# TensorE's score of the next head moved from the head of a step to its end, in a gated cross-attention and FFN kernel

## The chip, the cores and the metric

One core of one Trainium2 chip. The metric is the device time of one execution in microseconds (us); the median of three runs stands for a kernel.

## The reference

32 batches of 256 tokens of width 512. First a gated attention, with 16 heads of width 32, rotary positions, a padding mask and a causal mask; then a gated FFN with a hidden width of 1536:

```python
q, k, v = layernorm(x) @ Wq.T, ctx @ Wk.T, ctx @ Wv.T       # 16 heads of 32
scores = rope(q) @ rope(k).T / sqrt(32)                     # masked: padding and causal
x = x + tanh(g_xattn) * (softmax(scores) @ v @ Wo.T + bo)
h = silu(layernorm(x) @ w_gate.T) * (layernorm(x) @ w_up.T)
x = x + tanh(g_ffn) * (h @ w_down.T)
```

All is float32 at the interface. The kernel splits each operand of a projection into a rounded part and a rest (`_hi`, `_lo`) and multiplies hi by hi, hi by lo and lo by hi.

## The kernel before, in words

Two phases follow each other: attention for all 32 batches, then the FFN for all of them. The change touches the first alone. It is software-pipelined by hand: every engine walks through `body(b)` for b = -2 to 32, each of them 16 steps (s = 0 to 15), one step for each head, and all waits are semaphores against constants. In step s of body(b) TensorE (line 946) does, in this order:

- the score of head s+1 (`score`, line 895: two matmuls, lines 905 and 906, into one of two PSUM banks; it waits until the mask of the head two before it has emptied the bank, and at heads 0 and 8 until the stacks of q and k have landed),
- the turning of the probabilities of head s-2 (`transpose_probs`, line 909: three transposes, line 921, into the single bank `probt_ps`; it waits for that head's exponentials and for the copy that empties the bank of head s-3),
- in steps 3, 7, 11 and 15 the products of four heads with v (`products`, line 924),
- one quarter of a projection: q of batch b+1 in steps 0 to 3, v of b+1 in 4 to 7, o of b-1 in 8 to 11, k of b+2 in 12 to 15 (lines 816 and 838). In steps 4 and 6 the transposes of x (`transpose_x`, line 863) follow it; they wait for their PSUM bank, which in step 6 is the one that ScalarE empties with `copy_v` (line 498).

VectorE's step s (line 738) begins with `mask_scores` of head s (line 643: it adds the mask, takes the row's extreme, and writes `prob`). Then come, as the step has it: the copy of the turned probabilities of one head in four (line 659), the scaling of an output group (line 675), the inverse of the row sums (line 667), the rotary products that read a projection's bank (lines 605 to 621, q's in steps 3 and 5, k's in steps 15 and 0; q's wait until GpSimd has split k), the rounding of the context (`round_ctx`, line 623, step 8, after v has been projected), the scan of an FFN weight piece ahead of the mask of step 9 (line 692, bodies 0 to 23), the residual and so on. ScalarE's step s (line 535) is the copy of the turned probabilities of head s-2 (three heads in four, line 478), then the exponentials of head s (line 463), and in some steps a rounding or a copy behind them, `copy_v` in steps 6 and 8.

GpSimd (line 428) walks a list without steps: normalise x, then the rotary sums and the hi/lo splits of k (two halves), of q (two halves), between them two splits of the output, then the residual's bias (`residual`, line 414), the split of the context. The hi part of k (line 409) overwrites what the DMAs read that stack the keys, so it waits until all of those of the batch before have landed:

```python
for half in range(2):
    pool.wait_ge(stacked[name][half], b.count(16 * STACK_DMAS, 0))      # lines 406 to 409
pool.wait_ge(rope_added[name], b.count(4, 2 * u + 1))
nc.gpsimd.tensor_copy(t_hi[name][:, :, u, :], rope_sum[:, u, :, :])
```

SyncE issues all DMAs (line 343), in order. `stack_half` (line 306) writes the second half of a batch's keys and queries (heads 8 to 15) into the stacks when the batch before has scored its last head:

```python
sp.wait_ge(rope_split[name], b.count(2, 2))                             # line 310
sp.wait_ge(scored, (b + -1).count(H, HALF_HEADS * (half + 1)))          # line 312
```

Behind the twelve DMAs of that half, six for k and six for q, SyncE's queue has the residual's load, a weight piece, the first half's stacks, the loads of x and of the mask, the store of x2 and the load of the context.

Of the kernel before, what the change touches and what calls it, by code (L numbers as in the profile page):

```python
# [102 lines left out]
def attention_phase(nc, x, ctx_t, mask, g_xattn, wq_t, wk_t, wv_t, wo_t, bo, cos, sin, causal, ident, w_ffn, x2_dram, passage):  # L103
# [4 lines left out]
    with ExitStack() as ctx:  # L108
# [134 lines left out]
        def bank_of(what, b, half):  # L243
            return proj_ps[use_of(what, b, half) % len(proj_ps)]
# [555 lines left out]
        def _(pe):  # L800
            def wait_for_bank(what, b, half):

                former = former_use(what, b, half)
                if former is None:
                    return
                what, b, half = former
                if what in "qk":
                    pe.wait_ge(rope_read[what], b.count(2, half + 1))
                elif what == "v":
                    pe.wait_ge(v_copied, b.count(TT, half + 1))  # L810
                elif what == "o":
                    pe.wait_ge(x2_ready, b.count(TT, half + 1))
                else:
                    pe.wait_ge(x_split, b.count(2, half + 1))

            def project_across(name, b, u, tile):

                if not b.exists:
                    return
                if tile == 0:  # L820
                    if name == "k":
                        pe.wait_ge(weight_split, 1)
                        pe.wait_ge(ctx_split, b.count(1, 1))
                    else:
                        pe.wait_ge(weight_split, 2)
                        pe.wait_ge(x_split, b.count(2, 2))
                    wait_for_bank(name, b, u)
                hi, lo = {"q": (xnt_hi, xnt_lo), "k": (ctx_hi, ctx_lo)}[name]
                cols = slice((2 * u + tile) * P, (2 * u + tile + 1) * P)
                steps = [(wt, mv, k) for k in range(KT)  # L830
                         for wt, mv in ((w_hi[name], hi), (w_hi[name], lo), (w_lo[name], hi))]
                for i, (wt, mv, k) in enumerate(steps):
                    last = nc.tensor.matmul(bank_of(name, b, u)[:, tile * S:(tile + 1) * S], wt[:, k, cols], mv[:, k, :],
                                            start=(i == 0), stop=(i == len(steps) - 1))
                if tile == 1:
                    last.then_inc(projected[name], 1)
# [26 lines left out]
            def transpose_x(b, u):  # L863
                if not b.exists:
                    return
                pe.wait_ge(xn_ready, b.count(TT, TT))
                wait_for_bank("x", b, u)
                for k in range(2):
                    for t in range(TT):
                        at = (k * TT + t) * P  # L870
                        last = nc.tensor.transpose(bank_of("x", b, u)[:, at:at + P], x_raw[:, t, (2 * u + k) * P:(2 * u + k + 1) * P],
                                                   identity[:, :])
                last.then_inc(x_transposed, 1)

            def transpose_opening_x(u):

                pe.wait_ge(passage.xn_ready, TT)

                pe.wait_ge(masked, H * B)
                pe.wait_ge(wide_flag, 1)  # L880
                for k in range(2):
                    for t in range(TT):
                        at = (k * TT + t) * P
                        last = nc.tensor.transpose(score_ps[u][:, at:at + P], xn_opening[:, t, (2 * u + k) * P:(2 * u + k + 1) * P],
                                                   identity[:, :])
                last.then_inc(passage.x_transposed, 1)

            def count_wide():
                pe.wait_ge(ones_ready, 1)
                pe.wait_ge(wide_marked, 1)  # L890

                pe.wait_ge(masked, H * B)
                nc.tensor.matmul(score_ps[0][0:1, 0:1], weight_max[:, :], ones[:, :], start=True, stop=True).then_inc(wide_counted, 1)

            def score(b, h):
                if not b.exists:
                    return
                if h % (H // 2) == 0:
                    u = h // (H // 2)
                    pe.wait_ge(stacked["k"][u], b.count(16 * STACK_DMAS, 16 * STACK_DMAS))  # L900
                    pe.wait_ge(stacked["q"][u], b.count(16 * STACK_DMAS, 16 * STACK_DMAS))

                pe.wait_ge(masked, b.count(H, h - 1))
                bank = score_ps[h % 2]
                nc.tensor.matmul(bank[:, P:3 * P], stack["q"][:, h, P:2 * P], stack["k"][:, h, :], start=True, stop=True)
                nc.tensor.matmul(bank[:, 0:P], stack["q"][:, h, 0:P], stack["k"][:, h, 0:P],  # L906
                                 start=True, stop=True).then_inc(scored, 1)

            def transpose_probs(b, h):

                if not b.exists:
                    return

                last_b, last_h = b.head(h - 1)
                if dve_copies(last_h):
                    pe.wait_ge(probt_copied_dve, copied_by_dve(last_b, last_h))
                else:
                    pe.wait_ge(probt_copied_act, copied_by_act(last_b, last_h))
                pe.wait_ge(exp_done, b.count(H, h + 1))
                for k in range(3):  # L920
                    last = nc.tensor.transpose(probt_ps[:, k * P:(k + 1) * P], prob[:, h % 4, k * P:(k + 1) * P], identity[:, :])  # L921
                last.then_inc(prob_transposed, 1)

            def products(b, g):


                if not b.exists:
                    return
                if g == 0:
                    pe.wait_ge(v_copied, b.count(TT, TT))  # L930

                pe.wait_ge(out_scaled, b.count(KT, g - 1))
                pe.wait_ge(probt_copied_dve, copied_by_dve(b, HG * g))
                pe.wait_ge(probt_copied_act, copied_by_act(b, HG * g + HG - 1))
                bank = out_ps[g % 2]
                for t, (queries, lo) in enumerate(((slice(0, S), 0), (slice(P, S), S))):
                    for q in range(HG):
                        h = HG * g + q
                        nc.tensor.matmul(bank[q * DH:(q + 1) * DH, queries], v_sb[:, b.c, t, h * DH:(h + 1) * DH],
                                         probt[:, h % 8, lo:lo + queries.stop - queries.start], start=(t == 0), stop=(t == 1))  # L940
                pe.wait_ge(rcp_spread, b.count(HG, g + 1))
                for t in range(TT):
                    last = nc.tensor.transpose(bank[:, S + t * P:S + (t + 1) * P], rcp_wide[:, g % 2, t, :], identity[:, :])
                last.then_inc(pv_done, 1)

            def body(b):
                for s in range(H):
                    score(*b.head(s + 1))
                    transpose_probs(*b.head(s - 2))
                    if s % HG == HG - 1:  # L950
                        products(*b.group(s // HG - 1))
                    if b.row == B and s == 2:
                        count_wide()
                    if b.row == B and s == 4:
                        for u in range(2):
                            transpose_opening_x(u)
                    if s < 4:
                        project_across("q", b + 1, s // 2, s % 2)
                    elif s < 8:
                        project_along("v", b + 1, s // 2 - 2, s % 2)  # L960
                        if s % 2 == 0:
                            transpose_x(b + 2, s // 2 - 2)
                    elif s < 12:
                        project_along("o", b + -1, s // 2 - 4, s % 2)
                    else:
                        project_across("k", b + 2, s // 2 - 6, s % 2)

            pe.wait_ge(consts_loaded, 16 * CONSTS)
            body(Batch(-2))
            body(Batch(-1))  # L970
            each_batch(body)
            body(Batch(B))
            pe.wait_ge(wide_flag, 1)
# [386 lines left out]
```

## Time and profile before

| what | value |
|---|---|
| median of 3 runs | 2391.95 us (2387.97 to 2392.93) |
| the profiled execution's own time | 2392.97 us |
| its span in the trace | 2391.2 us |
| TensorE busy, share of the span | 97% |
| VectorE, ScalarE, GpSimd | 61%, 48%, 36% |

The span is the time from the first to the last instruction of the profile. A timeline row has the start, the duration, the engine, the line in the kernel, the operation, what it writes and reads, how many instructions it merges, and in brackets how long the engine was idle before it and what ended that. A row of the waits has the sum, the number and the longest of one kind of wait. A bounded row of the windows has the busy time and count of each engine, then the granted clock of TensorE, the busy share of the DMA engines and GB/s.

### The profile page before, as it was taken

The page shows a single profiled execution, that of the slowest core. Times are in us where ns is not written, and L with a number is a line of the kernel's source. Part 1 is how long each engine was busy: PE and PEld are TensorE (multiplying, and loading weights), DVE is VectorE, ACT ScalarE, POOL GpSimd, SP SyncE. Part 2 cuts the span into 40 slices and gives each one's busy share as a digit, 9 for nine tenths or more (in the row PEclk, how much of TensorE's full clock was granted, in tenths as well). Part 3 has the DMA queues.
Part 4 walks back from the last instruction along what each step waited for, and adds up shares of the span by engine and source line. Part 5 has one row for each costly group of instructions (what it writes and reads, how often), then busy time and mean ns, then how long its engine had stood idle before and what let it go on. Part 6 is the DMA issues. An engine that isn't in the chain of part 4 may idle for free. (4 is left out here: it accounts for less than half of the span.)

```text
span 2391.2 us, 51062 instructions
## 1 busy us (share of the span) xinstructions
PE 2317.6 (97%) x17666; PEld 2081.4 (87%) x17666; DVE 1469.2 (61%) x4653; ACT 1142.4 (48%) x3795; POOL 852.1 (36%) x839
## 2 busy tenths in 40 slices
PE   4999999999999999999978999999999999999999
PEld 4888888888888888888858999999999999999998
DVE  3677776776767767667647555555555555555554
ACT  2666666666666666666664222222222222222222
POOL 5667667676676676766620000000000000000000
PEclk9999999999999999999998999999999999999999
DMA  5888888988888888887754010000000001100100
GB/s 157 153 163 153 162 158 149 162 154 158 161 150 161 151 160 161 141 153 143 126 103 137 19 36 36 20 35 36 36 19 36 36 19 36 36 32 23 36 36 19
DMA packets 100290, 230.84 MB, mean 97 GB/s; under 512 B 16832, under 2 KB 21440, under 8 KB 99520
## 3 DMA queue, kind: packets, MB, share of 16 engines
q1 hardware_dynamic: 100032, 227.54, 47.2%
q8 instruction: 145, 2.38, 0.5%
q14 instruction: 113, 0.93, 0.2%
HBM read 94.31 MB, written 32.51 MB: 53 GB/s over the span
## 5 line engine op out<-in xcount | busy, mean ns | idle before, releaser
L1103 ACT ACTIVATE th<-gu_ps 128x256 f32<-128x256 f32 x384 | 148.2, 386 | 771.6 <-PE gu_ps L1255 771.6
L473 ACT ACTIVATE prob<-prob,neg_max 128x128 f32<-128x128 f32 (+1 forms) x1024 | 452.6, 446 | 32.7 <-DVE neg_max L654 32.4
L1182 DVE SCALAR_TENSOR_TENSOR silu<-th,gu_ps 128x256 f32<-128x256 f32 x384 | 161.8, 421 | 490.7 <-ACT th L1103 490.6
L1087 POOL TENSOR_TENSOR ffn_rstd<-ffn_var_eps,ffn_minus_half 128x2 f32<-128x2 f32 x31 | 21.4, 689 | 1064.5 <-DVE ffn_var_eps L1164 1064.5
L488 ACT ACTIVATE probt<-probt_ps 128x384 f32<-128x384 f32 x384 | 188.8, 492 | 346.2 <-PE probt_ps L921 343.8
L654 DVE CUSTOM_DVE_ANT_0 prob<-score_ps,mask_sb 128x128 f32<-128x128 f32 (+1 forms) x1024 | 319.4, 349 | 20.6 <-PE score_ps L906 19.4
L1267 PE MATMUL down_ps<-ffn_hi,hid_lo 128*128 128x512 f32 x768 | 304.3, 396 | 0.0
L1267 PE MATMUL down_ps<-ffn_hi,hid_hi 128*128 128x512 f32 x768 | 302.4, 394 | 0.9 <-DVE hid_lo L1195 0.9
L921 PE MATMUL probt_ps<-identity,prob 128*128 128x128 f32 x1536 | 261.8, 280 | 8.0 <-ACT probt L488 5.2
L1255 PE MATMUL gu_ps<-xnt_hi,ffn_hi 128*128 128x256 f32 x1536 | 250.7, 285 | 5.3 <-issue 5.3
L1255 PE MATMUL gu_ps<-xnt_lo,ffn_hi 128*128 128x256 f32 x1536 | 247.3, 283 | 3.8 <-issue 3.8
L1255 PE MATMUL gu_ps<-ffn_xt_hi,ffn_hi 128*128 128x256 f32 x1536 | 248.8, 284 | 0.0
L1255 PE MATMUL gu_ps<-ffn_xt_lo,ffn_hi 128*128 128x256 f32 x1536 | 245.7, 282 | 0.0
L1255 PEld LDWEIGHTS gu_ps<-xnt_hi,ffn_hi 128*128 128x128 f32 x1536 | 222.6, 191 | 20.4 <-issue 5.7
L1255 PEld LDWEIGHTS gu_ps<-ffn_xt_hi,ffn_hi 128*128 128x128 f32 x1536 | 221.4, 190 | 15.1
L1255 PEld LDWEIGHTS gu_ps<-xnt_lo,ffn_hi 128*128 128x128 f32 x1536 | 212.5, 192 | 4.1 <-issue 4.1
L1255 PEld LDWEIGHTS gu_ps<-ffn_xt_lo,ffn_hi 128*128 128x128 f32 x1536 | 211.0, 190 | 0.0
L473 ACT ACTIVATION_READ_ACCUMULATOR prob<-prob,neg_max 128x1 f32 x1024 | 195.3, 191 | 0.0
L425 POOL TENSOR_TENSOR ot_lo<-out_sb,ot_hi 128x256 fp32r<-128x256 f32 x128 | 94.5, 738 | 280.8 <-ACT ot_hi L533 280.8
L402 POOL TENSOR_TENSOR w_stage<-w_stage 128x256 f32<-128x256 f32 x256 | 183.9, 739 | 1.0 <-DVE w_stage L606 1.0
L665 DVE COPY probt<-probt_ps 128x384 f32<-128x384 f32 x128 | 71.4, 558 | 159.6 <-PE probt_ps L921 159.6
L921 PEld LDWEIGHTS probt_ps<-identity,prob 128*128 128x128 f32 x1536 | 159.9, 142 | 10.4 <-ACT probt L488 7.1
(113 smaller groups left out, 5692.4 us busy)
## 6 DMA issues: line engine op xcount, KB each, us to landing
k_stack<-kt_hi SPq DMA_DIRECT2D x256, 128.0 KB, 4.6
q_stack<-qt_hi SPq DMA_DIRECT2D x256, 128.0 KB, 6.1
w_stage<-in_ctx_t SPq DMA_DIRECT2D x32, 512.0 KB, 5.8
w_stage<-in_x SPq DMA_DIRECT2D x32, 512.0 KB, 6.9
k_stack<-kt_lo SPq DMA_DIRECT2D x128, 128.0 KB, 4.6
q_stack<-qt_lo SPq DMA_DIRECT2D x128, 128.0 KB, 6.8
x_res<-in_x SPq DMA_DIRECT2D x32, 512.0 KB, 7.1
out_y<-x_res SPq DMA_DIRECT2D x32, 512.0 KB, 2.6
```

The costliest lines, as they stand in the source:

```text
L402: last = nc.gpsimd.tensor_tensor(rope_sum[:, u, odd, :], rope_sum[:, u, odd, :], rope_sin[:, u, 1 - odd, :], ALU.add)
L425: nc.gpsimd.tensor_tensor(ot_lo[:, g, :], out_sb[:, g % 2, :], ot_hi[:, g, :].bitcast(F32), ALU.subtract).then_inc(out_split, 1)
L473: last = nc.scalar.activation(prob[:, h % 4, lo:hi], prob[:, h % 4, lo:hi], ACT.Exp, bias=neg_max[:, h % 4, t:t + 1], scale=-1.0, accum_ou ...
L488: nc.scalar.activation(probt[:, h % 8, :], probt_ps[:, 0:3 * P], ACT.Copy).then_inc(probt_copied_act, 1)
L654: last = nc.vector.tensor_tensor_reduce(out=prob[:, n, lo:hi], in0=score_ps[h % 2][:, lo:hi], in1=mask_sb[:, b.c, lo:hi], scale=-SCALE, sc ...
L665: nc.vector.tensor_copy(probt[:, h % 8, :], probt_ps[:, 0:3 * P]).then_inc(probt_copied_dve, 1)
L921: last = nc.tensor.transpose(probt_ps[:, k * P:(k + 1) * P], prob[:, h % 4, k * P:(k + 1) * P], identity[:, :])
L1087: nc.gpsimd.tensor_tensor(rstd[:, :], var_eps[:, :], minus_half[:, :], ALU.pow).then_inc(rstd_ready, 1)
L1103: nc.scalar.activation(th[:, k % 2, :], gu_ps[k % 3][:, 0:S], ACT.Tanh, scale=0.5 * DEQ).then_inc(tanh_done, 1)
L1182: nc.vector.scalar_tensor_tensor(silu2[:, k % 2, :], th[:, k % 2, :], 1.0, gu_ps[k % 3][:, 0:S], ALU.add, ALU.mult).then_inc(silu_done, 1)
L1255: last = nc.tensor.matmul(gu_ps[k % 3][:, w * S:(w + 1) * S], weights[:, k, w, i * P:(i + 1) * P], xt[b.c][:, i, :], start=(n == 0), stop= ...
L1267: last = nc.tensor.matmul(down_ps[b.c][t][:, :], hid_part[:, k % 3, t * P:(t + 1) * P], weights[:, k, WD, :], start=(k == 0 and n == 0), s ...
```

## The change

Within each step of the attention phase TensorE issues the score of head s+1 behind the projection's quarter (and behind the transposes of x in steps 4 and 6) in place of ahead of the turning of the probabilities. Nothing else moves, no wait is added or dropped, and every other engine's program is the same.

```diff
             def body(b):
                 for s in range(H):
-                    score(*b.head(s + 1))
                     transpose_probs(*b.head(s - 2))
                     if s % HG == HG - 1:
                         products(*b.group(s // HG - 1))
@@
                     else:
                         project_across("k", b + 2, s // 2 - 6, s % 2)
+                    score(*b.head(s + 1))
```

## Rows read from the trace of the kernel before

**Rows 1.** The windows view: 400 us in the middle of the attention phase.
```profile
200.00:600.00 400.00, 396.45 (x3286) 344.33 (x3284) 283.38 (x1060) 274.00 (x994) 273.85 (x268) 1.00 0.85 157
```

**Rows 2.** Who waited for whom, 100 to 1240 us: sum, times, longest.
```profile
POOL kt_hi L409 <- DMA k_stack<-kt_hi: 65.0, 30, 4.2
...
PEld score_ps L905 <- DVE neg_max L654: 8.6, 17, 0.9
PE proj_ps L871 <- ACT v_sb L503: 7.2, 29, 0.4
```

**Rows 3.** TensorE's timeline in body(6): turning in steps 5 to 10 (7 left out).
```profile
297.84 0.50 PE L921 MATMUL probt_ps<-identity,prob 128*128 128x128 f32 x3
...
299.77 0.51 PE L921 MATMUL probt_ps<-identity,prob 128*128 128x128 f32 x3
...
302.56 0.51 PE L921 MATMUL probt_ps<-identity,prob 128*128 128x128 f32 x3
...
305.63 0.50 PE L921 MATMUL probt_ps<-identity,prob 128*128 128x128 f32 x3
...
307.56 0.51 PE L921 MATMUL probt_ps<-identity,prob 128*128 128x128 f32 x3
...
309.73 0.51 PE L921 MATMUL probt_ps<-identity,prob 128*128 128x128 f32 x3
```

**Rows 4.** VectorE's timeline in body(6), steps 3 to 11.
```profile
293.12 0.69 DVE L606 TENSOR_TENSOR w_stage<-proj_ps,cos_sb 128x512 f32<-128x512 f32 x1 [0.98 <-POOL kt_lo L411]
...
294.32 0.28 DVE L654 CUSTOM_DVE_ANT_0 prob<-score_ps,mask_sb 128x128 f32<-128x128 f32 x1
...
294.87 0.42 DVE L681 TENSOR_TENSOR out_sb<-out_ps,rcp_across 128x256 f32<-128x256 f32 x1
...
296.67 0.69 DVE L606 TENSOR_TENSOR w_stage<-proj_ps,cos_sb 128x512 f32<-128x512 f32 x1
...
298.15 0.29 DVE L654 CUSTOM_DVE_ANT_0 prob<-score_ps,mask_sb 128x128 f32<-128x128 f32 x1 [0.19 <-PE score_ps L906]
...
305.65 2.33 DVE L628 CAST ctx_hi<-w_stage 128x1024 fp32r<-128x1024 f32 x1 [0.33 <-PE proj_ps L856]
...
308.77 0.28 DVE L654 CUSTOM_DVE_ANT_0 prob<-score_ps,mask_sb 128x128 f32<-128x128 f32 x1
...
310.35 0.56 DVE L665 COPY probt<-probt_ps 128x384 f32<-128x384 f32 x1 [0.33 <-PE probt_ps L921]
```

**Rows 5.** ScalarE's timeline in body(6), step 6: exponentials of head 6, `copy_v`.
```profile
300.32 0.39 ACT L473 ACTIVATE prob<-prob,neg_max 128x128 f32<-128x128 f32 x1
...
301.20 0.57 ACT L503 ACTIVATE v_sb<-proj_ps 128x512 f32<-128x512 f32 x1
```

**Rows 6.** GpSimd's timeline in body(6): k's first split, its second, the residual.
```profile
291.11 0.61 POOL L409 CAST kt_hi<-w_stage 128x512 fp32r<-128x512 f32 x1 [1.78 <-DMA k_stack<-kt_hi]
...
295.32 1.31 POOL L411 TENSOR_TENSOR kt_lo<-w_stage,kt_hi 128x512 fp32r<-128x512 f32 x1
...
305.04 2.39 POOL L419 TENSOR_TENSOR x_res<-x_res,gate_bo 128x1024 f32<-128x1024 f32 x1
```

**Rows 7.** Body(14): GpSimd, TensorE in steps 6 and 7, VectorE's mask of head 6.
```profile
590.52 0.61 POOL L409 CAST kt_hi<-w_stage 128x512 fp32r<-128x512 f32 x1 [4.22 <-DMA k_stack<-kt_hi]
...
596.73 0.51 PE L921 MATMUL probt_ps<-identity,prob 128*128 128x128 f32 x3
597.29 0.28 DVE L654 CUSTOM_DVE_ANT_0 prob<-score_ps,mask_sb 128x128 f32<-128x128 f32 x1
600.22 0.50 PE L921 MATMUL probt_ps<-identity,prob 128*128 128x128 f32 x3
```

**Rows 8.** The context's rounding, VectorE line 628: min, median, max in ns.
```profile
L628 DVE CAST ctx_hi<-w_stage x32: 694/2260/2791, 12.7 to 1160.0; 128x1024 fp32r<-128x1024 f32 x32
```

**Rows 9.** SyncE's waits, 200 to 1200 us; DMA windows around one stacking.
```profile
SPq L312 <- PE score_ps L906: 291.6, 54, 9.9
...
616.00:617.00 1.00, 1.00 (x11) 1.00 (x11) 0.38 (x1) 1.00 (x5) 0.00 (x0) 1.00 0.86 348
```

## The prediction

> **What bounds the kernel now.** I read the page first, then stretches of the span, then the waits of the attention phase, then the timelines of single bodies. TensorE is the bound: it is busy 396.45 of 400 us in the middle of the attention [rows 1]. So an edit that only reorders TensorE can win what idle time is left, 3.55 us in 400, and it loses whatever new wait it makes. The FFN phase has its own program and stays as it is.
>
> Two of TensorE's waits recur: the transposes of x in step 6, which wait for ScalarE's copy of v (7.2 us, 29 times, 0.25 each), and the score, which waits for VectorE's mask (8.6 us) [rows 2]. Body(6) shows both. A step is taken from one turning of probabilities to the next. Step 6 lasts 302.56 - 299.77 = 2.79, with the first wait in it. Step 8 lasts 1.93, but step 9, with the same work, 2.17: there the score of head 11 waits for the mask of head 9 [rows 3], which stands at 308.77, behind the rounding of the context (305.65 to 307.98) and, in the 0.79 between the two, the scan [rows 4].
>
> **What the change does to the order.** Along the queue, the cycle "projection, score, turning" stays. What changes is the head: the score just ahead of the turning of head s-2 was that of head s+1, and becomes that of head s. Every score comes one step later, and the same matmuls are issued, so TensorE's own work costs nothing more: its cover is its own queue. Three things hang on the score: the mask and exponentials of that head, all of VectorE's work queued behind the mask, and SyncE's stacking DMAs.
>
> *The head's own chain* has room. The mask now starts where the next head's mask could start at the earliest, 0.31 us after the step's first turning (298.15 against 297.84) [rows 3, 4]. The mask takes 0.55 (294.32 to 294.87), the exponentials and their reads 0.88 (300.32 to 301.20) [rows 4, 5]: about 1.8 us in all, against two steps of at least 1.92 until this head is turned. I cost it at nothing; its cover is those two steps, and where VectorE comes late by over 2 us the cover is gone. The wait for a score bank gets a step of slack and should vanish as such.
>
> *Term 1, VectorE in steps 5 and 6.* VectorE used to mask head 5 and 6 early. Now head 5's mask takes the place of the row at 298.15. Behind it come the inverse of the sums (0.55 and 0.15; the 0.15 is an estimate, what two masks leave of the 1.25 from 308.77 to 310.02, when VectorE was free again, with an inverse between them), then q's two rotary products, 1.20 (293.12 to 294.32) [rows 4]. So head 6's mask starts at 298.15 + 0.55 + 0.15 + 1.20 = 300.05, which is 0.28 after step 6 begins. Body(14) shows what a late mask of head 6 costs: it started at 597.29, 0.56 after the step began, and that step took 600.22 - 596.73 = 3.49, 0.70 more than 2.79, because exponentials, copy of v and transposes of x follow each other [rows 3, 5, 7]. At 0.28 the cost is 0.70 - (0.56 - 0.28) = **0.42 us a body**. In 30 bodies (those that transpose x and rotate q) that is 12.6. It can't be below 0 if the mask holds its place; its upper end is body(14)'s 0.70.
>
> *Term 2, the stacking DMAs.* SyncE waits for the last score of the batch before (291.6 us, 54 times, two for each batch) [rows 9]; that score moves by one step, 1.92. GpSimd in turn waits for these DMAs before it can write k's hi part, 30 times, 65.0 us, so 2.17 on average [rows 2]: it has nothing to lose, and each us by which they land later delays its whole list. Bounds of the shift: 1.92 if the landing moves with the issue, 0.9 if the DMA engines were the limit. The lower end comes from the store of x2 and the context's load ahead of it: they keep the engines at a share of 0.86 when the stacking starts [rows 9], and their own trigger, VectorE's residual, moves less than a step. I take 1.6, nearer to the full step, as GpSimd's waits follow the landing itself.
>
> In body(6) k's first cast starts 299.77 - 291.11 = 8.66 ahead of step 6, in body(14) 596.73 - 590.52 = 6.21 ahead [rows 3, 6, 7]. Average: 8.66 - (2.17 - 1.78) = 8.27; after the shift about 6.7. q's second rotary product waits for k's second split, which ends 296.63 - 291.11 = 5.52 after the cast [rows 6]. The product and then head 6's mask follow, 5.56 + 1.20 = 6.76 after the cast; that is later than term 1's 0.28 into step 6 when the cast is less than 6.5 ahead of it. Two bodies, 14 and 24, have casts as late as rows 7: their excess is 6.5 - (6.21 - 1.6) = 1.9 each, 0.7 of it paid before. Some five more lie so little under the average that the shift takes them past the bound, by 0.2 to 0.6. Together 2 x 1.2 + 1.4: **+3.8**. Bounds: 0 with a shift of 0.9, 8 with the whole 1.92.
>
> *Term 3, VectorE in steps 8 to 11.* VectorE's rounding of the context started as soon as v was projected, 305.65 [rows 4]. Now it is behind the mask of head 8 (0.31 after 305.63), 0.55, and the scaling, 0.42: at 306.91 at the latest. GpSimd's residual, at 305.04 before, moves by 1.6 less term 1's 0.42 to 306.22, still ahead [rows 3, 4, 6]. That order matters: the rounding took from 0.694 to 2.79 us [rows 8], and in body(6) it ended 307.98, 0.55 after GpSimd's residual ended at 307.43 [rows 4, 6], as in the other bodies where GpSimd had started first. So it ends not by its own start but by GpSimd's end: 306.22 + 2.39 + 0.55 = 309.16. The copy of head 8's turned probabilities follows scan, mask 9, inverse and mask 10, so it ends 310.02 - 307.98 + 0.56 = 2.60 later, 311.76. TensorE wants that bank at step 11; without the old wait, and with steps 9 and 10 as long as step 8, that begins 305.63 + 3 x 1.93 = 311.42: a stall of 0.34, both counted from an unmoved step 8, in place of the 0.24 [rows 3, 4]. In later bodies it grows with the lateness, up to 0.34 + (8.66 - 1.6 - 6.5) = 0.9, where term 2 begins to rule and moves TensorE along; where GpSimd was early it is 0. I take 0.5 as the mean of bodies 1 to 23, 11.5 us, against 5.3 of old waits in step 9 (an estimate, 0.24 in 22 bodies; the waits view has 8.6 in 17 [rows 2], the weight loads' share with it): **+6.3**. Bounds: -5.3 (all of it gone, if the rounding slips in ahead of the residual) and 23 x 0.9 - 5.3 = +15. Bodies from 24 have no scan, 0.8 less, so nothing.
>
> The Trainium skill (SBUF - State Buffer, "SBUF: two separate sides") says that VectorE's copies and casts from SBUF and GpSimd share one pair of ports as an exclusive lock: whichever starts first has it for the whole instruction, and the other waits. The 0.55 after the residual's end agrees. By that rule term 3 is a race that either side can win, and the second rival is its other outcome; by a rule of shared bandwidth the rounding would lengthen only in part and term 3 would be near its lower end.
>
> **The sum.** 12.6 + 3.8 + 6.3 = 22.7 us against the profiled execution's 2392.97. That one lies 1.0 above the median of the runs, so against the median: 2391.95 + 22.7 = **2414.7**, 0.95% slower. Bodies 30 to 32 lack projections and are paced by ScalarE's copy and exponentials, one head in 1.5 us; the score is still ahead there. I count nothing.
>
> **Rivals.**
> - *Waits doubled.* Bodies get longer by waits on probabilities too: lateness over 2 us in VectorE makes the exponentials of heads 4, 5 or 9 miss their turning. For it: two bodies already have casts 2.4 us later than body(6). Against it: the average after the shift stays under 1.9 later. Price: another 1 us in 30 bodies: 2445. It decides when k's cast comes, on average, 5.7 us ahead of step 6 in place of 6.7.
> - *The rounding slips ahead of the residual.* It is ready 0.6 after it in body(6), and within 0.1 in late bodies. Term 3 turns to -5.3, the sum to 11.1: 2403.
> - *The DMA landing does not move*, since the engines were the limit, for example. Then term 2 is 0 and GpSimd's residual ends before term 3 bites: 12.6 - 5.3 = 7.3: 2399.
> - *All hidden:* ScalarE turns out ahead by enough for x's transposes. Within 0.2% of before: 2392.
> - *Faster:* the mask wait of the score [rows 2] goes, 5.3 us, and the transposes of x wait no longer than before. It sits in step 9 and decides if head 6's mask starts no later than 0.14 us ahead of step 6's start (0.28 - 0.42). Its price is -5.3: 2387. Against it: VectorE's order puts 1.9 us of work between head 5's mask and head 6's.
>
> **Chances.** Forecast 0.56; doubled waits 0.11; rounding first 0.15; landing unmoved 0.09; hidden 0.05; faster 0.04. The forecast by its bounds spreads from 2402 to 2432. The range 2398 to 2438 takes in it, the rounding, most of the unmoved landing, and the lower part of the doubled waits. A difference under 0.2%, 4.8 us, can't be told from none here. Slower by more: 0.56 + 0.11 + 0.15 and most of 0.09, less the part of the low cases that comes to under 4.8: 0.87. Same 0.09, faster 0.04.
>
> **What would show it.** The profile after should have: the wait of x's transposes for the copy of v at about 0.65 a time and not 0.25, 29 times; GpSimd's wait for the k stack near 3.8 a time and not 2.17; the score's wait for the mask gone; a new wait of the turning for VectorE's copy in step 11 of bodies before 24, and none after; heads' own exponentials never waited for except in the two late bodies. It would be wrong if step 6 stays at 2.79, if GpSimd's wait stays at 2.17, or if the turnings of many steps wait for ScalarE.

## The result, and the profile after

The changed kernel takes 2414.36 us (median of 4 runs, 2410.69 to 2414.97) against 2391.97 for the kernel before: a ratio of 1.0094, 95% interval 1.0076 to 1.0111. The profiled execution took 2414.38 us with a span of 2412.6.

The windows view of the same 400 us as in [rows 1] (bounds, length, then busy time and count of TensorE, its weight loads, VectorE, ScalarE and GpSimd, then clock, DMA share, GB/s):

```profile
200.00:600.00 400.00, 390.22 (x3220) 338.52 (x3219) 283.72 (x1042) 277.34 (x975) 266.46 (x259) 1.00 0.84 155
```

TensorE's idle time has grown from 3.55 to 9.78 us, at an unchanged clock of 1.00, and it got through 3220 matmuls in place of 3286. So the time is lost in waits. The waits view of the kernel after, from 100 to 1270 us (sum, times, longest), beside [rows 2]:

```profile
ACT prob L473 <- DVE neg_max L654: 97.1, 143, 2.5
POOL kt_hi L409 <- DMA k_stack<-kt_hi: 86.3, 30, 5.2
...
PE proj_ps L871 <- ACT v_sb L503: 14.5, 29, 0.8
PEld probt_ps L921 <- DVE probt L665: 13.0, 21, 2.0
...
PEld score_ps L905 <- DVE neg_max L654: 0.9, 5, 0.2
```

The transposes of x now wait 0.50 a time for the copy of v, where it was 0.25. The score's wait for its bank has gone, and a wait of the turning for VectorE's copy has come (10.0 us in 17 waits on TensorE's own row). GpSimd waits 2.88 a time for the key stacks, not 2.17. ScalarE waits 97 us for masks, 143 times, and most of that costs nothing: ScalarE is not the bound.

Body(6) again, TensorE's turnings from step 5 to step 11, with the transposes of x of step 6; it answers to [rows 3]:

```profile
301.32 0.50 PE L921 MATMUL probt_ps<-identity,prob 128*128 128x128 f32 x3
303.25 0.51 PE L921 MATMUL probt_ps<-identity,prob 128*128 128x128 f32 x3
305.85 0.63 PE L871 MATMUL proj_ps<-identity,w_stage 128*128 128x128 f32 x4 [0.51 <-ACT v_sb L503]
306.50 0.50 PE L921 MATMUL probt_ps<-identity,prob 128*128 128x128 f32 x3
309.56 0.51 PE L921 MATMUL probt_ps<-identity,prob 128*128 128x128 f32 x3
311.49 0.50 PE L921 MATMUL probt_ps<-identity,prob 128*128 128x128 f32 x3
313.41 0.51 PE L921 MATMUL probt_ps<-identity,prob 128*128 128x128 f32 x3
...
315.97 0.53 PE L921 MATMUL probt_ps<-identity,prob 128*128 128x128 f32 x3 [0.46 <-DVE probt L665]
```

Step 6 is 306.50 - 303.25 = 3.25 (2.79 before), step 9 is 1.92 (2.17), step 10 is 315.97 - 313.41 = 2.56. VectorE's timeline of the same body, beside [rows 4]:

```profile
301.63 0.29 DVE L654 CUSTOM_DVE_ANT_0 prob<-score_ps,mask_sb 128x128 f32<-128x128 f32 x1 [0.73 <-PE score_ps L906]
...
302.31 0.64 DVE L606 TENSOR_TENSOR w_stage<-proj_ps,cos_sb 128x512 f32<-128x512 f32 x1
...
303.56 0.29 DVE L654 CUSTOM_DVE_ANT_0 prob<-score_ps,mask_sb 128x128 f32<-128x128 f32 x1
...
310.77 2.62 DVE L628 CAST ctx_hi<-w_stage 128x1024 fp32r<-128x1024 f32 x1
313.31 0.94 DVE L695 TENSOR_REDUCE piece_max<-piece 128x1 f32<-128x768 int32 x1
314.17 0.28 DVE L654 CUSTOM_DVE_ANT_0 prob<-score_ps,mask_sb 128x128 f32<-128x128 f32 x1
...
315.35 0.55 DVE L665 COPY probt<-probt_ps 128x384 f32<-128x384 f32 x1
```

And GpSimd's, beside [rows 6]:

```profile
292.48 1.44 POOL L402 TENSOR_TENSOR w_stage<-w_stage 128x256 f32<-128x256 f32 x2
296.52 0.61 POOL L409 CAST kt_hi<-w_stage 128x512 fp32r<-128x512 f32 x1 [2.60 <-DMA k_stack<-kt_hi]
...
310.44 2.40 POOL L419 TENSOR_TENSOR x_res<-x_res,gate_bo 128x1024 f32<-128x1024 f32 x1
```

Both chains of the prediction can be read here. Head 5's mask starts with its score (301.63), the inverse and two rotary products follow, head 6's mask starts at 303.56, 0.31 into step 6. The rounding of the context is ready at 310.77; GpSimd's residual has started 0.33 before it and runs until 312.84; the rounding ends 313.39, 0.55 later. Then the scan, two masks, and the copy of head 8's turned probabilities, which ends 315.90; the turning of step 11 starts at 315.97.

A third effect is too short for the waits view. The first matmul of v's projection in step 6 writes the PSUM bank that q's second rotary product reads (the three projection banks are used in turn, `wait_for_bank`), so it waits for that product. Here are the product and that matmul after, then the matmul before in body(6) and in body(14):

```profile
302.86 0.68 DVE L606 TENSOR_TENSOR w_stage<-proj_ps,sin_sb 128x512 f32<-128x512 f32 x1
303.69 0.47 PE L856 MATMUL proj_ps<-wv_hi,ctx_hi 128*128 128x512 f32 x1
```

```profile
300.03 0.48 PE L856 MATMUL proj_ps<-wv_hi,ctx_hi 128*128 128x512 f32 x1
...
597.52 0.47 PE L856 MATMUL proj_ps<-wv_hi,ctx_hi 128*128 128x512 f32 x1 [0.28 <-DVE w_stage L606]
```

The matmul starts 0.44 after the step's turning, where it was 0.26, and 0.79 in body(14). In body(6) the turning's own recorded 0.50 covers the delay, so no idle time is shown. In this kernel it costs nothing by itself: the transposes of x behind it wait for the copy of v in any case.

### The profile page after: what moved, and what is told of

The parts are those of the page before. It is cut to its first block and busy times, and to the rows that moved or that the text cites. A ratio compares the mean times of both kernels' runs of the same rounds, so it can differ in the third digit from the quotient of the medians.

```text
span 2412.6 us, 51062 instructions
## 1 busy us (share of the span) xinstructions
PE 2325.6 (96%) x17666; PEld 2086.2 (86%) x17666; DVE 1473.5 (61%) x4653; ACT 1168.2 (48%) x3795; POOL 850.7 (35%) x839
## 3 DMA queue, kind: packets, MB, share of 16 engines
q8 instruction: 145, 2.38, 0.5%
## 5 line engine op out<-in xcount | busy, mean ns | idle before, releaser
L1195 DVE TENSOR_TENSOR hid_lo<-hid,hid_hi 128x256 fp32r<-128x256 f32 x384 | 163.1, 425 | 1.5 <-PE down_ps L1267 0.6
```

The costliest lines, as they stand in the source:

```text
L1195: nc.vector.tensor_tensor(hid_lo[:, k % 3, :], hid[:, k % 2, :], hid_hi[:, k % 3, :].bitcast(F32), ALU.subtract).then_inc(hid_split, 1)
```

## The experiments

The following table has, for every kernel, the mean lengths of the steps that differ, worked out from the starts of the turnings in each timeline over bodies 1 to 23, how far k's first cast is ahead of step 6 and when the rounding of the context ends after the start of step 8 (both over bodies 1 to 29), and the median time. The median is that of all the kernel's runs. "Ratio" is to the kernel before as it was timed together with each (medians 2390.89 to 2392.18), with its 95% interval; the interval of one row often overlaps the next, and then the lengths of the steps carry the argument.

```
                            step 6  step 9  step 10  k cast  rounding  median   ratio (95%)
                                                     ahead   ends      us
before                       2.82    2.16    1.93    8.33    2.10      2391.97
after                        3.30    1.93    2.35    6.88    3.64      2414.36  1.0094 (1.0076, 1.0111)
head 15 early                3.34    1.93    2.19    7.43    3.16      2408.78  1.0073 (1.0060, 1.0086)
head 15, add early           3.31    1.93    2.21    7.61    2.98      2409.08  1.0071 (1.0058, 1.0084)
heads 5, 6 early             3.01    1.93    2.52    7.07    3.78      2410.17  1.0080 (1.0067, 1.0093)
scan later                   3.34    1.93    1.94    6.74    3.74      2403.85  1.0046 (1.0033, 1.0060)
residual behind context      3.28    1.93    1.93    6.93    1.90      2401.94  1.0042 (1.0029, 1.0055)
copy_v first                 2.56    1.93    2.26    6.99    3.02      2388.04  0.9985 (0.9974, 0.9996)
copy_v first, scan later     2.62    1.93    1.96    6.86    2.86      2381.01  0.9951 (0.9939, 0.9964)
on the kernel before:
head 15 late                 2.87    1.93    1.93    7.22    1.44      2388.93  0.9992 (0.9982, 1.0001)
scan later                   2.83    1.93    1.93    8.34    2.01      2386.95  0.9983 (0.9974, 0.9993)
copy_v first, scan later     2.38    1.93    1.93    8.47    1.81      2371.66  0.9916 (0.9903, 0.9929)
```

**Head 15's score early again, on the changed kernel.** It separates the stacking's trigger from the rest.

```diff
                 for s in range(H):
+                    if s == 14:
+                        score(*b.head(s + 1))
                     transpose_probs(*b.head(s - 2))
...
-                    score(*b.head(s + 1))
+                    if not (s == 14):
+                        score(*b.head(s + 1))
```

> The changed kernel, but with the score of head 15 (step 14) back at the head of its step; the other fifteen stay at the end. This gives SyncE its trigger for the second stacks one step sooner. Theory (three terms: head 6's mask late by its place, stacking late, rounding of the context behind GpSimd's residual): k's cast is again 8 us or more ahead of step 6, GpSimd's residual ends before it matters, step 10 falls from about 2.35 to 1.93, step 6 stays at 3.25 against 2.79: 2392 + 13.5 - 5.3 + 1 = 2401 us. Rival A (the shorter lead of every score itself is what costs, by waits spread over many steps): at most 1/16 of the loss comes back, 2413. Rival B (the stacking's trigger is the whole loss): 2392.

Measured: 2408.78. Both rivals fall: more than one sixteenth of the loss came back, and far from all of it. But my number was 8 us off as well. SyncE did issue the stacking 4.6 us before the next body's step 0, against 4.8 in the kernel before and 2.9 in the changed one. Yet k's cast came only 0.55 us sooner. What was still late was the store of x2 and the load of the context: issued 6.9 us before step 0, 8.0 in the kernel before, because VectorE's residual product in step 12 stands behind a mask that is now late.

**Head 15 early, and that product ahead of the mask of step 12.**

```diff
+                    if s == 12:
+                        add_residual(b + -1, 1)
                     mask_scores(b, s)
...
                     if s in (11, 12):
-                        add_residual(b + -1, s - 11)
+                        if s == 11:
+                            add_residual(b + -1, 0)
                         statistics(b + 3, s - 11)
```

> The changed kernel with head 15's score at the head of step 14, and with VectorE's second residual product of step 12 ahead of that step's mask. With head 15 early alone, k's cast came only 0.55 us sooner, and what was still late was the store of x2 and the load of the context (1.1 us), which share the DMA engines with the stacks. Theory: both parts together restore the lateness of the kernel before: k's cast 8.2 us or more ahead of step 6, step 10 at 1.93 to 1.97, step 6 unchanged at 3.25 to 3.3: 2402 us. Rival (the lateness comes from GpSimd's own list): cast still 7.4 ahead, 2408.

Measured: 2409.08, so this expectation missed: the issue of the store is back at 8.0 and that of the stacks at 4.6 before step 0, and still the cast is 7.61 ahead on average, and widely spread: 8.7 and more in bodies 2, 12, 16 and 18, but 6.0 to 6.5 in 11, 17 and 19 to 21. The DMA view of this run from 150 to 1150 us (KB each, median us from issue to landing):

```profile
x_scratch<-x_res SPq DMA_DIRECT2D x27, 512.0 KB, 5.3
w_stage<-in_ctx_t SPq DMA_DIRECT2D x27, 512.0 KB, 7.6
```

and of the kernel before:

```profile
x_scratch<-x_res SPq DMA_DIRECT2D x27, 512.0 KB, 3.1
w_stage<-in_ctx_t SPq DMA_DIRECT2D x27, 512.0 KB, 5.7
```

The transfers ahead of the stacks take 2 us longer each. Why is open. That the first stacks, which GpSimd's later list releases, now run into them would fit, but no run separates it.

**Head 15's score late, on the kernel before**, the other half of the same question: the later trigger alone.

```diff
                 for s in range(H):
-                    score(*b.head(s + 1))
+                    if s != 14:
+                        score(*b.head(s + 1))
...
+                    if not (s != 14):
+                        score(*b.head(s + 1))
```

> The kernel before, with one score of sixteen at the end of its step, that of head 15 (step 14). So it has the later trigger of the stacking DMAs alone. Theory: k's cast comes 1.4 us later in all bodies, which head 6's mask does not feel (it starts 1.6 ahead of step 6), and GpSimd's residual now starts 0.2 or more after the rounding of the context is ready, so the rounding goes first, takes 0.7, and the waits of the score in step 9 (5.3 us) vanish: 2387 us, faster than the kernel before. Rival B: 2405 to 2414. Rival A: 2392 to 2393.

Measured: 2388.93, 0.9992 (0.9982 to 1.0001), so not slower, and not surely faster. GpSimd waits longer, and VectorE's rounding is now ahead of GpSimd's residual in every body, as expected, but it takes about twice the 0.7 that was expected; waits from 100 to 1240 us, and VectorE's line 628 from 150 to 1150 us (min, median, max in ns):

```profile
POOL kt_hi L409 <- DMA k_stack<-kt_hi: 98.5, 30, 5.3
```

```profile
L628 DVE CAST ctx_hi<-w_stage x27: 851/1362/1787, 154.8 to 1116.1; 128x1024 fp32r<-128x1024 f32 x27
```

The median was 2304 ns in the kernel before. What lengthens it here is the GpSimd instruction ahead of the residual, the last split of q, which is under way at the start of the rounding in bodies 1 to 29. One of them, VectorE and then GpSimd:

```profile
191.69 1.73 DVE L628 CAST ctx_hi<-w_stage 128x1024 fp32r<-128x1024 f32 x1 [0.33 <-PE proj_ps L856]
```

```profile
191.59 1.29 POOL L411 TENSOR_TENSOR qt_lo<-w_stage,qt_hi 128x512 fp32r<-128x512 f32 x1
192.84 2.86 POOL L419 TENSOR_TENSOR x_res<-x_res,gate_bo 128x1024 f32<-128x1024 f32 x1
```

The rounding ends at 193.42, 0.54 after the split's end, the same distance as from the residual's end in body(6). It is still early enough that the wait of step 9 goes, 2.16 to 1.93. The trigger alone moves k's cast by 1.1 us; what makes up the rest of the changed kernel's 1.45 is not shown, as the run before this one took the store back and gained little. And it alone costs nothing, as nothing on TensorE's path hangs on it while head 6's mask is early.

**Heads 5 and 6 early again, on the changed kernel** (the same edit as the first, with `s in (4, 5)`).

> The changed kernel, but with the scores of heads 5 and 6 (steps 4 and 5) back at the head of their steps. Theory: head 6's mask is no longer held by the place of head 5's score, only by k's second split, so step 6 falls from 3.25 to about 2.9; in return TensorE reaches step 8 0.35 sooner than GpSimd, so the rounding waits 0.3 longer in most bodies, and slips ahead of the residual in a few of the late ones: 2403 us (2400 to 2409). Rival B (stacking's trigger is the whole loss) and rival A (spread): 2413 or above.

Measured: 2410.17, a third of the gain that was expected, and its interval overlaps the changed kernel's, so the steps must speak. Head 6's mask now starts 0.17 ahead of step 6 on average and step 6 fell by 0.3, not 0.35. But what it wins is given back in step 10, which grew from 2.35 to 2.52: TensorE gets to step 8 sooner, GpSimd's residual doesn't, and the rounding ends 3.78 after the step's start. None of the races flipped, which I had counted on.

**The scan in step 13**, on the changed kernel.

```diff
-                    if b.row == PIECES * HT and s == 9:
+                    if b.row == PIECES * HT and s == 13:
                         mark_wide()
-                    elif 0 <= b.row < PIECES * HT and s == 9:
+                    elif 0 <= b.row < PIECES * HT and s == 13:
```

> The changed kernel, with VectorE's scan of a weight piece moved from step 9 to step 13 (same work, same count). Theory: the chain rounding, scan, masks, copy of head 8's turned probabilities loses 0.8 us, so step 10 is 1.93 in all bodies and the 9.7 us of it go: 2404.7 us; step 6 stays at 3.25. Rivals A and B: no change from 2414.4, as the scan is no part of the score's lead or of the stacking.

Measured: 2403.85, within 1 us of the expectation. Step 10 is 1.94 and step 6 nearly unchanged, so the loss of step 10 is that of the chain with the scan in it.

**GpSimd's residual behind its split of the context**, on the changed kernel: the other way to break that chain.

```diff
-                residual(b + -1)
                 if not (b + 2).is_first:
                     split_ctx(b + 2)
+                residual(b + -1)
```

> The changed kernel, with GpSimd's residual moved behind its split of the context. Theory (the rounding of the context waits for the end of a GpSimd instruction that started before it): the instruction ahead of it is now q's last split, which ends about 0.7 us into step 8, so the rounding, ready at 1.2, takes 0.7 and ends at 1.9 in place of 3.6; step 10 is 1.93 in all bodies: 2405 us, unless VectorE's residual in step 11 then waits for GpSimd's. Rival: the rounding is slow by itself at this place, or by the DMA traffic, and stays above 2 us: 2414.

Measured: 2401.94, 3 us under the expectation; step 10 is 1.93 and the rounding ends 1.90 after the start of step 8, both as expected. VectorE's line 628 over the same stretch, first of this kernel, then of the changed one:

```profile
L628 DVE CAST ctx_hi<-w_stage x27: 681/684/686, 157.5 to 1129.4; 128x1024 fp32r<-128x1024 f32 x27
```

```profile
L628 DVE CAST ctx_hi<-w_stage x27: 1562/2392/2885, 159.8 to 1142.1; 128x1024 fp32r<-128x1024 f32 x27
```

The same instruction, at the same place in VectorE's queue, takes 0.681 to 0.686 in all 27 bodies when no GpSimd instruction is under way, and 2.4 (median) when one has begun. Nothing but GpSimd's order was changed, so this excludes the rival.

**copy_v ahead of the exponentials in step 6.** If head 6's mask costs only through the transposes of x, cutting them loose must remove that cost. The edit on the changed kernel, with the scan in step 13 too:

```diff
+                    if s == 6:
+                        copy_v(b + 1, 0)
                     exponentials(b, s)
...
-                    if s in (6, 8):
-                        copy_v(b + 1, (s - 6) // 2)
+                    if s == 8:
+                        copy_v(b + 1, 1)
```

> The changed kernel with the scan in step 13 and, in step 6, ScalarE's copy of v ahead of the exponentials of head 6, so that the transposes of x no longer hang on head 6's mask. Theory: step 6 falls to 2.55 and step 10 to 1.93, and nothing else is left of the change's cost: 2383 us, below the kernel before. Rival A (the shorter lead costs in other places too): 2390 or above.

> The kernel before with the same two edits. Theory: step 6 is 2.55 instead of 2.8 (7 us) and step 9 is 1.93 (5.3 us): 2379 us. The score's place is then worth under 5 us between this one and the changed kernel with the same edits. Rival A: it is still worth 15 or more.

Measured: 2381.01 on the changed kernel and 2371.66 on the one before, both faster than either kernel. The first is 2 us from its expectation; the second is 7 us below, as step 6 fell to 2.38 and not to 2.55. The score's place is worth 9.3 us between these two, between what theory and rival gave. Theory had left out a wait, the one of v's projection for the bank that q's second rotary product reads. With the copy of v out of the way it stands alone: over bodies 1 to 29 the projection starts 0.51 after step 6's turning on the changed kernel and 0.26 on the one before, about 7 of the 9.3 us. Step 6 is 2.53 in most bodies against 2.38, and 2.86 to 3.07 in bodies 1, 11, 13 and 18. The rest is step 4 of body 1 (3.61, where it is 2.36 in most) and the last bodies. That the late product is what holds the projection is read from the trace; no run moves it. The windows view of the kernel before with both edits shows TensorE busy for all of these 400 us, so no wait is left to take out there:

```profile
200.00:600.00 400.00, 400.00 (x3338) 351.65 (x3337) 288.04 (x1076) 278.89 (x1012) 284.93 (x275) 1.00 0.86 160
```

This run also shows the race of the two engines in its closest form. Rounding and residual of two neighbouring bodies on the changed kernel with both edits, VectorE and then GpSimd:

```profile
158.12 2.94 DVE L630 CAST ctx_hi<-w_stage 128x1024 fp32r<-128x1024 f32 x1
...
194.86 0.82 DVE L630 CAST ctx_hi<-w_stage 128x1024 fp32r<-128x1024 f32 x1
```

```profile
158.10 2.41 POOL L419 TENSOR_TENSOR x_res<-x_res,gate_bo 128x1024 f32<-128x1024 f32 x1
...
195.08 2.85 POOL L419 TENSOR_TENSOR x_res<-x_res,gate_bo 128x1024 f32<-128x1024 f32 x1
```

At 158.10 the residual was first by 0.02, and the rounding took 2.94. At 194.86 the rounding was first by 0.22 and took 0.82 (0.68 alone; q's last split still ran until 195.14), and the residual 2.85 in place of 2.41. In every kernel here, wherever GpSimd's residual had started first, in bodies 1 to 29, the rounding ended 0.55 to 0.59 after the residual's end.

**The two edits apart:** copy_v first on the changed kernel, and the scan later on the one before.

> The changed kernel with one edit: in step 6 ScalarE copies v ahead of head 6's exponentials; the scan stays in step 9. Theory: step 6 falls from 3.3 to 2.55 (21 us). TensorE then reaches step 8 sooner against GpSimd, so the race of the rounding and the residual flips by bodies, as in the run with both edits: some 8 of 23 lose and have step 10 at 2.8, the others win and have 1.93, which takes about 3 us more: 2390 us. If the race did not matter: step 10 would be longer everywhere, 2399.

> The kernel before with the scan in step 13 alone. Theory: only the score's wait in step 9 goes, 0.23 in 23 bodies: 2386.5 us. Step 6 stays at 2.8 with its wait for the copy of v. With it the two edits of the faster kernel can be told apart: 13 to 15 us must then be copy_v's, more than the 7.2 us that the waits view shows for it.

Measured: 2388.04 and 2386.95, each within 2 us. In the first, 10 of the 23 bodies lose the race and have step 10 from 2.55 to 2.84, the other 13 have 1.93; 8 losers had been expected. From the second, copy_v is worth 2386.95 - 2371.66 = 15.3 us on the kernel before (16.4, each taken against the kernel before timed with it); step 6 falls from 2.83 to 2.38, which is 13 us in 29 bodies.

## Why the prediction was right, and where not

The sum was 22.7 us, measured were 22.4. That it comes so close is in part luck: a term that was too large and parts that were counted at nothing make up for each other. Summed over bodies 1 to 29 from the turnings in the two timelines:

```
                       predicted   in the trace
step 6 (terms 1, 2)    +16.4       +13.5
step 9 (old wait)       -5.3        -5.3
step 10 (term 3)       +11.5        +9.7
other steps              0          +0.6
before body 1, bodies
30 on, FFN               0          +2.9 (of the span's 21.4)
```

*What bounds it, and the head's own chain:* right. TensorE lost by waits alone. Its turnings wait for ScalarE's copies or exponentials hardly more than before, although ScalarE itself waits 97 us for masks.

*Term 1:* right, and the most exact part. Head 6's mask was put at 0.28 into step 6, it came at 0.31; the cost was to be 0.42 a body, and most bodies show 3.25 against 2.79, 0.46. The experiments with copy_v show that the cost goes through the transposes of x. The prediction overlooked a second wait in the same step, that of v's projection for q's second rotary product. Body(14), from which the price was read, has it too: its projection starts 0.79 and not 0.26 after the turning, 0.53 late in a step that is 0.70 longer. The price held all the same, because in both the copy of v ends last. What it foretold of the view missed: the wait was to be 0.65 a time and is 0.50. Over bodies 1 to 29 the projection starts 0.22 later, and only the other 0.25 appear as idle time ahead of the transposes.

*Term 2:* the direction was right and the size too large; this is the mis-sized term. The shift was taken as 1.6 and is 1.45 (8.33 to 6.88 ahead on average), so the average is nearly as forecast, 6.9 against 6.7. The extra of 3.8 hung on two very late bodies staying very late, and they didn't: the least lead is 6.01, and bodies 14 and 24 are 7.44 and 7.31. Five others have a longer step 6 now (12, 13, 16, 18 and 28, 3.49 to 3.71 against 3.25), 1.7 us together, against the 1.4 that bodies 14 and 24 had paid before and do no more: some 0.3 us is left of the 3.8. The reading behind the shift was incomplete as well: I had the landing follow its trigger. Trigger alone 1.1 (head 15 late), trigger taken back 0.55 (head 15 early), trigger and store taken back 0.73: the rest of the 1.45 stays open.

The forecast for GpSimd's wait missed: 3.8 a time was foretold, 2.88 is measured. Body(6) shows why. GpSimd's list reached that wait at 292.48 + 1.44 = 293.92, 9.3 us ahead of step 6; in the kernel before it was there at 291.11 - 1.78 = 289.33, 10.4 ahead [rows 3, 6]. Over bodies 1 to 29 it is 9.7 against 10.4, and those 0.7 are what the wait lacks. The prediction treated the head of that list as unmoved. What stands ahead of it is a split of the output, which waits for ScalarE's rounding, 2.27 in this body and 1.70 in the kernel before:

```profile
287.65 0.73 POOL L425 TENSOR_TENSOR ot_lo<-out_sb,ot_hi 128x256 fp32r<-128x256 f32 x1 [2.27 <-ACT ot_hi L533]
```

That ScalarE's rounding is late because the exponentials in its queue are, is argued and not tried.

*Term 3:* the mechanism was right in each link: in body(6) the rounding ends 0.55 after the residual, as computed, and the stall was to be 0.34 where it is 2.56 - 1.93 = 0.63, because this body's cast was 6.73 ahead and not the 7.06 that a shift of 1.6 gives. The mean of 0.5 was 0.42. The lower end, the rounding slipping ahead, happened in no body of the changed kernel, and in 13 of the 23 with copy_v first, where step 6 is 0.7 shorter. The net of the term was written as 6.3, where 11.5 - 5.3 is 6.2. The Trainium skill (SBUF - State Buffer, "SBUF: two separate sides") has GpSimd and a VectorE instruction in a two-port mode, which it says a float32 copy within SBUF enters, on a port pair with an exclusive lock, taken by whichever starts first. The two bodies that 0.02 and 0.22 us decided agree, 2.94 against 0.82.

*The old wait of step 9* went as forecast. *The last bodies* were counted at nothing; 2.9 us of the span's growth lie there and were not examined.

None of the rivals occurred: neither the doubled waits nor the rounding first, the hidden or the faster outcome, and the landing moved. The spread "from 2402 to 2432" is not what the prediction's own bounds add up to: all lower ends with term 1 as forecast give 2399, all upper ends 2436.

## What to carry to other kernels

When one engine's instructions move in its queue, its own time doesn't change; list everyone who waits for what moved, and for each of them what is queued behind it. Here two of three chains cost something only because of an unrelated neighbour (a copy behind the exponentials, a bias add on GpSimd). Moving two such neighbours, the copy and the scan, won 20 us on the kernel before, about as much as the score's move lost. A trace often holds the experiment already: bodies that happened to run late priced the mask's delay to 0.04 us. But such a price may hold more than one wait: here it held two, and the second came to light when the first was taken out.

## What had not been expected of the hardware

A short wait of TensorE costs more than the view shows. In the kernel before, the transposes of x wait 0.25 a time, 7.2 us in all; taking the wait away shortened step 6 by 0.45, which is 13 us in 29 bodies, and the kernel by 15.3 us. TensorE's timeline in step 6 of a kernel that has the wait (the one before with the scan later) shows what the idle time leaves out:

```profile
300.20 0.39 PE L856 MATMUL proj_ps<-wv_lo,ctx_hi 128*128 128x512 f32 x1
300.43 0.40 PE L856 MATMUL proj_ps<-wv_hi,ctx_lo 128*128 128x512 f32 x1
301.06 0.63 PE L871 MATMUL proj_ps<-identity,w_stage 128*128 128x128 f32 x4 [0.23 <-ACT v_sb L503]
```

The projection's matmuls start every 0.23 us and are recorded as 0.40 long (their ends are modelled in this profile), so each overlaps the next by 0.17. Without a wait the transposes would start near 300.66, as they do where the wait is gone: over bodies 1 to 29 of the kernel before with both edits they start 0.24 after the last matmul's start. Here they start at 301.06, 0.40 late, of which the view counts the 0.23 from the recorded end of the last matmul. So this wait costs the shown idle time and the lost overlap.
